# A GRU over 200 steps on eight cores: second part of the first two steps scanned into SBUF, tile 1's candidate columns projected in step 1, four dummy products fewer, zh and nzc on one semaphore

## The edit

The second half's scan of steps 0 and 1 writes to a new SBUF tensor, `scanned_early`, in place of the candidate's PSUM columns; tanh and nzc of that half read it there. The projection of tile 1's candidate columns, which stood in step 2 between the products of nzc and those of h, stands in step 1 between the update gate's projection and the transpose of tile 2, behind a wait for both scans of step 1. The dummies after the constants' waits are 10 instead of 14. The semaphores of zh and nzc are one, `s_shares`, which counts three per step; VectorE's wait for h ahead of zh and its separate wait for zh ahead of h are gone.

```diff
--- before.py
+++ after.py
@@ -31,7 +31,7 @@
 AT_ONCE = 3
 FIRST_ROWS = 8
 WARM_FIRST = 16
-WARM_SECOND = 14
+WARM_SECOND = 10
 WARM_GAP = 3
 PINNED = 1.0e30
 HALVES = 2
@@ -90,6 +90,7 @@
         nzc = sb("nzc", [P, SEQS])
         z = sb("z", [P, SEQS])
         gated = sb("gated", [P, 2 * SEQS])
+        scanned_early = sb("scanned_early", [P, SEQS])
         r = gated[:, 1::2]
         exps = sb("exps", [SEQS, CLASSES])
         probs = sb("probs", [SEQS, CLASSES])
@@ -149,7 +150,9 @@
 
         def scanned(t, i):
 
-            return scanned_first if i == 0 else pairs(cand_step(t), 1)
+            if i == 0:
+                return scanned_first
+            return scanned_early[:, :] if t < TILE_STEPS else pairs(cand_step(t), 1)
 
         def cand(t, i):
             return scanned(t, i)[:, 1::2]
@@ -203,8 +206,7 @@
         s_z = sem("z_ready")
         s_tanh = sem("cand_ready")
         s_pre = sem("pre_ready")
-        s_zh = sem("zh_ready")
-        s_nzc = sem("nzc_ready")
+        s_shares = sem("zh_then_both_parts_of_nzc_ready")
         s_zeroed_h = sem("first_h_zeroed")
         s_h = sem("h_ready")
         s_logits = sem("logits_summed")
@@ -216,6 +218,7 @@
 
         ROW_STEPS = 4
         BIAS_STEPS = 3
+        SHARES = 1 + HALVES
 
         Z_BIAS, R_BIAS, CAND_H_BIAS = 0, 1, 2
 
@@ -311,15 +314,13 @@
 
             def keep_share(t):
 
-                pe.wait_ge(s_zh, t)
+                pe.wait_ge(s_shares, SHARES * (t - 1) + 1)
                 by_columns(step_cols(r_bank, t), gate(U_sb, 1), zh[:, :], False, False)
 
             def new_share(t):
 
-                pe.wait_ge(s_nzc, HALVES * t)
+                pe.wait_ge(s_shares, SHARES * t)
                 by_columns(step_cols(r_bank, t), minus_U[:, :], nzc[:, :], False, True).then_inc(s_reset, 1)
-                if t == TILE_STEPS:
-                    project_tile(c_bank, 1, 2)
                 pe.wait_ge(s_h, HALVES * t)
                 by_columns(cand_h_step(t), gate(U_sb, 2), h[:, :], False, True).then_inc(s_r_and_share, 1)
                 by_columns(step_cols(z_bank, t), gate(U_sb, 0), h[:, :], False, True).then_inc(s_update, 1)
@@ -365,6 +366,8 @@
                     project_tile(r_bank, 1, 1)
                     pe.wait_ge(s_z, t + 1)
                     project_tile(z_bank, 1, 0)
+                    pe.wait_ge(s_pre, HALVES * (t + 1))
+                    project_tile(c_bank, 1, 2)
                     turn(2)
                 elif t < GROUP:
                     project_tile(r_bank, t, 1)
@@ -389,7 +392,7 @@
 
             pe.wait_ge(s_out_params, 32)
             pe.wait_ge(s_tanh, HALVES * STEPS)
-            pe.wait_ge(s_nzc, HALVES * STEPS)
+            pe.wait_ge(s_shares, SHARES * STEPS)
             pe.matmul(logits, ident[:, 0:SEQS], bout_sb[:, :], start=True, stop=False, skip_group_check=True)
             pe.wait_ge(s_h, HALVES * STEPS)
             pe.matmul(logits, h[:, :], Wout_sb[:, :], start=False, stop=True,
@@ -497,18 +500,15 @@
                 dve.wait_ge(s_z, t + 1)
                 if t == 0:
                     dve.wait_ge(s_zeroed_h, 1)
-                else:
-                    dve.wait_ge(s_h, HALVES * t)
-                dve.tensor_tensor(zh[:, :], z[:, :], h[:, :], ALU.mult).then_inc(s_zh, 1)
+                dve.tensor_tensor(zh[:, :], z[:, :], h[:, :], ALU.mult).then_inc(s_shares, 1)
 
                 for i in range(HALVES):
                     dve.wait_ge(s_tanh, HALVES * t + i + 1)
                     dve.scalar_tensor_tensor(out=half(nzc, i), in0=half(z, i), scalar=1.0, in1=cand(t, i),
-                                             op0=ALU.subtract, op1=ALU.mult).then_inc(s_nzc, 1)
-
-                dve.wait_ge(s_zh, t + 1)
+                                             op0=ALU.subtract, op1=ALU.mult).then_inc(s_shares, 1)
+
                 for i in range(HALVES):
-                    dve.wait_ge(s_nzc, HALVES * t + i + 1)
+                    dve.wait_ge(s_shares, SHARES * t + 1 + i + 1)
                     dve.tensor_tensor(half(h, i), half(zh, i), half(nzc, i), ALU.subtract).then_inc(s_h, 1)
 
             dve.wait_ge(s_logits, 1)
```

## The computation

```python
x = emb[item_seq]                      # 512 sequences x 200 steps, D = 128, f32
mask = item_seq != 0
def step(h, (x_t, m_t)):
    mx = x_t @ W + b_i                 # 128 x 384
    mh = h @ U + b_r
    z = sigmoid(mx[:, :D] + mh[:, :D])
    r = sigmoid(mx[:, D:2*D] + mh[:, D:2*D])
    hh = tanh(mx[:, 2*D:] + r * mh[:, 2*D:])
    return where(m_t, z * h + (1 - z) * hh, h)
h_last = scan(step, zeros, (x, mask))
return softmax(h_last @ Wout + bout)   # 100 classes
```

## Baseline

| | before |
|---|---|
| time, median of 3 runs | 334.31 us (334.28 to 334.70) |
| profiled execution, its own time | 333.57 us |
| its span, slowest core (core 2) | 331.8 us |
| spans of cores 0, 1, 2, 3 | 331.7, 331.2, 331.8, 331.3 us |
| spans of cores 4, 5, 6, 7 | 329.9, 330.8, 330.2, 329.7 us |
| granted TensorE clock, all cores | 0.996 to 1.000 |
| busy: PE, PE weight load, DVE, ACT | 96%, 64%, 69%, 73% |
| chain that ended last, by engine | PE 79%, DVE 10%, issue 5%, ACT 4% |

### Profiler output for the unedited kernel

The page is one execution under the profiler, slowest core; times in us unless marked ns, Lnnn a source line. Parts: engine busy times, 40 slices in busy tenths (PEclk is TensorE's granted clock), DMA queues, the critical chain, the costliest instruction groups (busy, mean ns, idle before and its releaser), DMA issues.

```text
span 331.8 us, 11023 instructions; the slowest of 8 cores (329.7 to 331.8 us)
## 1 busy us (share of the span) xinstructions
PE 318.5 (96%) x3750; PEld 211.2 (64%) x3750; DVE 230.1 (69%) x1418; ACT 243.8 (73%) x1207; POOL 95.9 (29%) x110
## 2 busy tenths in 40 slices
PE   8899999999999999999999999999999999999994
PEld 6666666666666666666666666666666666666662
DVE  2567667776777777777776777677766777677764
ACT  4567777777777777777777777777777777777764
POOL 5423233232232332322323323233232332332200
PEclk9999999999999999999999999999999999999999
DMA  3100000001100100001000000000000100101000
GB/s 82 42 18 18 26 27 19 25 18 27 28 18 24 27 19 27 17 24 28 18 26 24 19 26 19 26 26 18 26 19 25 26 19 26 28 16 26 19 2 4
DMA packets 4200, 7.84 MB, mean 24 GB/s; under 512 B 2288, under 2 KB 2544, under 8 KB 4144
## 3 DMA queue, kind: packets, MB, share of 16 engines
q0 software_dynamic: 3200, 6.56, 7.4%
q1 hardware_dynamic: 800, 0.57, 0.8%
q10 hardware_dynamic: 144, 0.00, 0.0%
HBM read 7.10 MB, written 0.03 MB: 21 GB/s over the span
## 4 chain that ended last, share of the span: by engine, by line
PE 79%; DVE 10%; issue 5%; ACT 4%; DMA 1%; ACTq 0%; DVEq 0%
PE bank L307 49%; PE bank L294 26%; DVE bank L494 5%; ACT gated L426 4%; PE bank L309 3%; DVE zh L502 2%; DVE bank L491 2%; DMA items_sb<-items 1%; PE bank L302 1%; ACT L448 0%; DVE h L512 0%; DVE nzc L506 0%; ACT z L429 0%; DVE row L467 0%; ACT bank L432 0%
## 5 line engine op out<-in xcount | busy, mean ns | idle before, releaser
L263 POOL DMA_INDIRECT x<-emb,row x100 | 94.5, 945 | 214.6 <-DVE bank L494 208.2
L491 DVE TENSOR_TENSOR_SCAN bank<-gated,bank 128x64 f32<-128x64 f32 x200 | 59.1, 296 | 93.8 <-ACT gated L426 85.2
L294 PE MATMUL bank<-xT,W_sb 128*128 128x256 f32 x288 | 100.7, 431 | 0.0
L307 PE MATMUL bank<-h,U_sb 128*64 128x64 f32 x796 | 88.6, 234 | 0.7 <-DVE h L512 0.7
L309 PE MATMUL bank<-h,U_sb 128*64 128x64 f32 x796 | 88.6, 234 | 0.0
L426 ACT ACTIVATE gated<-bank 128x32 f32<-128x32 f32 x200 | 40.0, 200 | 65.5 <-PE bank L309 64.6
L307 PEld LDWEIGHTS bank<-zh,U_sb 128*64 128x64 f32 x398 | 38.0, 134 | 67.7 <-DVE zh L502 35.3
L506 DVE SCALAR_TENSOR_TENSOR nzc<-z,bank 128x32 f32<-128x32 f32 x400 | 72.6, 188 | 0.0
L432 ACT ACTIVATE bank<-bank 128x32 f32<-128x32 f32 x400 | 71.7, 182 | 0.1
L307 PE MATMUL bank<-zh,U_sb 128*64 128x64 f32 x398 | 65.4, 246 | 6.5 <-DVE zh L502 1.0
L307 PEld LDWEIGHTS bank<-h,U_sb 128*64 128x64 f32 x796 | 61.1, 136 | 6.9 <-DVE h L512 1.1
(11 more groups left out here) (53 smaller groups left out, 249.4 us busy)
## 6 DMA issues: line engine op xcount, KB each, us to landing
x<-emb,row POOLq DMA_INDIRECT x100, 2.5
W_sb<-W SPq DMA_DIRECT2D x1, 192.0 KB, 3.1
U_sb<-U SPq DMA_DIRECT2D x1, 192.0 KB
items_sb<-items SPq DMA_DIRECT2D x1, 50.0 KB, 2.5
Wout_sb<-Wout SPq DMA_DIRECT2D x1, 50.0 KB
bout_sb<-bout SPq DMA_DIRECT2D x1, 50.0 KB
probs_out<-probs SPq DMA_DIRECT2D x1, 25.0 KB, 1.8
both<-b_both ACTq DMA_DIRECT2D x1, 3.0 KB, 2.6
```

Source lines behind the costliest of these rows:

```text
L263: pool.indirect_dma_start(x[:, q, :], None, emb, bass.IndirectOffsetOnAxis(row[:, q:q + 1], 0)).then_inc(s_x[q % GATHERS], 16)
L294: return pe.matmul(cols, gate(W_sb, n), xT[g % 2][:, :], start=False, stop=False, skip_group_check=True)
L307: pe.matmul(out[0:P // 2, :], weights[:, 0:P // 2], moving, start=start, stop=stop, tile_position=(0, 0), skip_group_check=True)
L491: dve.tensor_tensor_scan(scanned(t, 0), pairs(gated, 0), pairs(cand_step(t), 0), 0.0, ALU.mult, ALU.add).then_inc(s_pre, 1)
```

## A guess before measuring

The kernel was taken as bound by the recurrence, 200 steps of about 1.6 us, rings of short waits between TensorE, ScalarE and VectorE. Gains of 0.3 + 0.05 = 0.35 us gave 333.9 us, range 333.0 to 334.5.

## On the chip

Run time went down by 0.50%.

| | before | after |
|---|---|---|
| time, median of 10 runs each | 334.57 us | 332.94 us |
| ratio, 95% interval | | 0.9950 (0.9929 to 0.9971) |
| spans of cores 0 to 3 | 331.7, 331.2, 331.8, 331.3 us | 329.9, 329.8, 329.9, 330.8 us |
| spans of cores 4 to 7 | 329.9, 330.8, 330.2, 329.7 us | 328.1, 328.0, 328.7, 328.3 us |
| instructions recorded on a core | 11023 | 10616 |

A forecast was written before the change was run, and what follows sets the result against it.

The forecast's parts named there:

- worth zero by this row: VectorE's two waits fewer per step: h's second half needs the second nzc anyway, so the gain was put at zero.
- The case named for a larger gain: If h's path sets the step, each step gains 10 ns and the time is about 332 us; no separate chance given.
- Dummies, forecast 0.3 us: Ahead of the first transpose: four dummies fewer take away 0.43 us, of which the slowest core should keep about 0.3.
- this limit for one core: Core 1 already idles 0.38 us before its first transpose, waiting for gathered rows, so fewer dummies gain it nothing.
- the worst case: Moved projection delays step 2 by 0.4 us more; fewer dummies leave TensorE's clock lower at first, 0.6 more: 334.9 us.
- Candidate columns, forecast 0.05 us: Projection moved out of step 2: the same 0.41 us is paid one step earlier, with about 0.05 us gained.
- The half steps with an SBUF operand: Two half steps with an SBUF operand: the rows gave no price, so none was put in the sum.

## Review

### Why the prediction was wrong

The result: 332.94 us against 334.57, a ratio of 0.9950 (0.9929 to 0.9971). Forecast were 333.9 us, 0.3 us from four dummies fewer, 0.05 us from the earlier projection of the candidate columns, and nothing from VectorE's two waits per step. Taken from the 334.31 us it started from, this sum gives 333.96.

**The main cause: three long steps that the two separate waits made possible, 0.96 us of the 1.6.** A VectorE instruction can start up to 0.37 us late, with its operands there, at every 128th of the engine's records, semaphore instructions counted (59 modulo 128, called a crossing here). At most crossings nothing is late; that a stall comes there too and something else hides it is inferred. It showed only where the crossing came right behind an instruction that only waits, or one further. Before, each step had two of these, 9 records in all, and three crossings fell on a half of h: steps 18, 89 and 146 took 1.92, 1.85 and 1.92 us instead of 1.58, 0.96 us together, on every core. A fourth made step 118 0.1 us longer. The change dropped both waits. No record behind the first steps is late any more, in any of the 11 crossings, of which, counted in the same way, two fall on a half of h. With the semaphores and waits changed alone the time fell from 334.11 to 332.88 us, ratio 0.9971 (0.9952 to 0.9990), with the long steps gone and the common step unchanged.

**What shows that it is the place and not the wait.** With one record more, of waits already met, ahead of step 0, in 4.5 us of idle time, and the steps as before, the long steps became 32, 89 and 160. With it behind the last step they stayed at 18, 89 and 146. With one of the two waits put back in all 200 steps, and the crossing always on the first scan, the time kept all of the gain, 0.9950 (0.9934 to 0.9966) of before. With that wait and the crossing led through all eight places of a step, the delay showed on the two halves of h alone, by 0.28 to 0.37 us.

**The step that failed: "worth zero by this row".** The row showed a common step, and for it the forecast was right: h's second half needs nzc's second half, the products of h follow those of nzc, and 200 waits back in place, of one of the two kinds, cost nothing. But 197 steps say nothing of the other three. The trace had them: TensorE's weight loads waited for h three times in 200 steps, 1.1 us in all, where no other step had such a wait. A row with a count of 3 for an event of every step was the sign that was overlooked. The case named for a larger gain, 10 ns in each step or 2 us in all, was nearer in its total than the sum, by luck: the common step didn't change.

**Dummies, forecast 0.3 us.** Alone they gave 334.38 against 334.11 us, ratio 1.0014 (0.9995 to 1.0033). Core by core the median span fell by 0.1 us. This term was too large. The first transpose then waits for gathered rows on six of eight cores, 0.30 us on one where nothing but the dummies had held it. The forecast had this limit for one core (idle until 7.61 us) and did not carry it over to the others. In that kernel's profile one core also idled 1.02 us in step 0 and then had the clock at its lower level for most of 4 us, which was named beforehand only as a part of the worst case.

**Candidate columns, forecast 0.05 us.** Alone they gave 333.52 against 333.87 us, ratio 0.9995 (0.9985 to 1.0004). The trace has 0.1 to 0.2 us on cores 0 to 3 and 0.3 on cores 4 to 7, from the first step's scan to the fifth's. The reading was of the right kind and too small, by a factor of three or more: with the projection out of the way, the products of h follow those of nzc, and only a part of its 0.41 us is paid again in step 1. The half steps with an SBUF operand, for which no price was taken, have a small one: the second half's tanh takes 0.23 us on SBUF against 0.18 to 0.19 in PSUM, and step 0 became 0.05 us longer.

**How the parts add up, and what stays open.** By ratios of the times, 0.9971, 1.0014 and 0.9995, the three parts make 0.998 together, against 0.995 for all; the intervals overlap. The time is that of the slowest core, and single cores with a slow start stretch it. The median span of each core is steadier: averaged over the cores it fell by 1.2 us with the semaphores alone, 0.1 with the dummies and 0.2 with the candidate columns, together 1.5 us of the 1.6. Of the 1.2 us, the four longer steps explain about 1.1. The traces of before and after have 0.27 us less up to scan 0, on cores whose start also differs by up to 0.6 us from one to the next, so one profile of each doesn't price the start.

**Why a separate wait exposes it: inferred.** A record was late only right behind a separate wait or one further. With two such waits in a step the 8 KB packets of instructions start just ahead of VectorE's record 61 to 66 modulo 128, just past the 59, and with one ahead of 57 to 64. With none they start ahead of 46 to 49: if the crossing lies at 59 there too, as it does in all six kernels that showed it, the stream is then read some 10 to 15 records, about two steps, ahead of the work, and a stall of 0.35 us has 3 us to hide in. The place of the crossing in the kernels without separate waits is inferred, since nothing is late in them, and that a packet is VectorE's own is read off its rhythm. The Trainium skill, page "Perfetto Trace Analysis", section "Per-engine timelines", has a sequencer-only instruction wait in the sequencer itself, while an instruction of VectorE takes its wait into a queue and frees the sequencer to decode on. The packets' starts agree with it: 46 to 49 without a separate wait, 57 and later with one or two.

### What to carry to other kernels

Look at the outliers of a regular loop and not only at its common step: take the start of each step, list the steps that are longer on all cores, and count which record they fall on, semaphore instructions too. If the numbers agree modulo a power of two, the place in the instruction stream is the likely cause, and one wait more in an idle place tests it: the long steps should move. Fewer separate wait instructions then helped here twice, with fewer crossings and, as far as the packets tell, with the stream read further ahead. Before pricing the removal of filler ahead of a loop, check what each core would wait for next.

### What the runs showed of the hardware

Apart from scans right behind an inserted wait, every instruction of VectorE that was late on all cores, behind the first steps, was a record 59 modulo 128 of its stream or followed one, in all six kernels in which any was late: before, those with only the dummies or only the candidate columns changed, the two with one record more ahead of the steps or behind them, and the one with the crossing led through eight places. The delay of a half of h is 0.35 to 0.37 us right behind a separate wait and 0.28 to 0.30 us one further; at zh, behind its own wait, it is 0.14 us. Behind step 18's late record, on core 2 of before, an 8 KB packet of the queue named "instruction" starts at 41.8 us, 0.7 us after h.

The Trainium skill, page "Runtime: NRT & Kernel Launch", section "Instruction fetch mechanics", says that an engine's instructions come through a FIFO refilled in blocks of 16 KiB, 256 instructions, and that the cost of crossing such a boundary is one DMA tail-bump, "mostly hidden". On this chip's VectorE the late records lie at multiples of 128 records from each other, with packets of 8 KB at one in 128, and a half of h was late at three of the 14 crossings; here the measurement decides. The page of before also has 30 instruction packets of 16 KB, in another queue. By the rule itself ("mostly hidden") the trace agrees: 10 of 14 crossings show no delay and one has 0.14 us.

Six waits in a row on VectorE made three records, and two made one. A separate instruction that held the wait for TensorE and ScalarE ahead of a scan delayed the scan by 0.10 us, in seven of seven places; one with a wait already met, ahead of h, cost nothing measurable in 200 steps.

TensorE's granted clock fell to its lower level, 1.2 GHz, in the first 20 us of profiles with 10 dummies: on 5 of 40 cores in five kernels. In the profiles with 14 it fell on none of 40. Each of the five had just stood idle, with a step 0 of 2.5 us or more; one core with 10 dummies and such a step 0 kept its clock, and so did both such cores with 14. That is what was seen, and too few to prove it. Against the number of dummies as the whole cause speaks that with 14, too, single cores have a mean granted clock of 0.983 to 0.992 over a run, in 5 of 25 runs of before on one chip; with the dummies alone changed it was 6 of 12. Of the two cores with 14 dummies that kept the clock in their profiles, core 7 of the kernel with the semaphores alone changed idled 1.19 us; its TensorE row, and its stretch from 12 to 16 us with the clock at 1.00:

```profile
13.90 0.71 PE L302 MATMUL bank<-xT,W_sb 128*128 128x128 f32 x4 [1.19 <-ACT gated L427]
```
```profile
12.00:16.00 4.00, 2.81 (x40) 2.19 (x37) 1.34 (x9) 1.32 (x8) 1.70 (x2) 1.00 0.07 19
```
